# A mamba and expert layer: state products of the two heads alternated, x turned once, and the front of the kernel re-ordered

## The edit

- x, once normalised, is transposed as it is (two 128x128 transposes for a sequence, where there were four of a copy with each half twice). Both parts of a stack read the same half of the result.
- The stacks' unshifted parts of both sequences are written first, and the products for dt wait for these alone. Each convolution waits for the shifted part.
- The weights and taps go to buffers of their own and are regrouped: ten transfers instead of seven from SyncE's queue ahead of the experts' weights, and the taps all from ScalarE's queue (five transfers as before). The z weights are loaded in two halves, as are the output weights.
- GpSimd makes the taps of two groups before it makes the decay rate.
- TensorE's order: `proj_c(0)` ahead of the spreads, `conv(2, 0)` ahead of `scores_of(1)`, `proj_c(3)` ahead of `experts_input(0)`, one half step moved ahead of `squares_of(3)` and one ahead of `experts_input(1)`. The copy of the output weights on ScalarE comes earlier, and what depends on the number of half steps moves by one on ScalarE and VectorE.
- `y_of` alternates between the heads after each product.

```diff
-        uT_ps = [[bank[4 * s + d] for d in range(D)] for s in range(S)]
+        uT_ps = [bank[4 * s][:, 0:L] for s in range(S)]
...
-        mo_ps = bank[1][:, L:L + D * C].rearrange("p (d c) -> p d c", d=D)
+        mo_ps = (bank[0][:, L:L + C], bank[5][:, 0:C])
...
-            sp.dma_start(wc[:, 0, 0:4 * P], wc_d[:, 0, 0:4 * P]).then_inc(inw_in[0], 16)
-            sp.dma_start(wc[:, 0, 6 * P:10 * P], wc_d[:, 0, 6 * P:10 * P]).then_inc(taps_in[0], 16)
-            sp.dma_start(wc[:, 1, 4 * P:10 * P], wc_d[:, 1, 4 * P:10 * P]).then_inc(taps_in[1], 16)
+            halves_of = [slice(d * HALF, d * HALF + HALF) for d in range(D)]
+            for d in range(D):
+                sp.dma_start(inw[:, d, :], wc_d[:, d, P:TAPS_AT]).then_inc(inw_in[d], 16)
+            for d in range(D):
+                sp.dma_start(z_w[halves_of[d], :], wc_d[halves_of[d], d, 0:P]).then_inc(z_in, 16)
+            for d in range(D):
+                sp.dma_start(mo_sb[halves_of[d], :, :], mo_d[:, 2 * d:2 * d + 2, :]).then_inc(mo_in, 16)
...
-            pool.wait_ge(few_copied, 1)
-            pool.tensor_tensor(minus_a[:, 0:1], euler, dt_col[:, 1:2], ALU.pow).then_inc(ea_ready, 1)
-            pool.wait_ge(ea_ready, 1)
-            pool.tensor_tensor(minus_a[:, 1:2], minus_a[:, 0:1], minus, ALU.mult).then_inc(ea_ready, 1)
+                pool.tensor_tensor(wp[:, d, 2 * g:2 * g + 2, :], tap_sb[:, d, 2 * g:2 * g + 2, :],
+                                   bc(inw[:, d, g * P:g * P + P], 1, 2), ALU.mult).then_inc(wp_ready, 1)
+
             pool.wait_ge(inw_in[0], 16)
             pool.wait_ge(tap0_in, 16)
             taps_of(0, 0)
             pool.wait_ge(taps_in[0], 16)
             taps_of(0, 1)
+            pool.wait_ge(few_copied, 1)
+            pool.tensor_tensor(minus_a[:, 0:1], euler, dt_col[:, 1:2], ALU.pow).then_inc(ea_ready, 1)
+            pool.wait_ge(ea_ready, 1)
+            pool.tensor_tensor(minus_a[:, 1:2], minus_a[:, 0:1], minus, ALU.mult).then_inc(ea_ready, 1)
...
-            act.dma_start(wc[:, 0, 4 * P:6 * P], wc_d[:, 0, 4 * P:6 * P]).then_inc(tap0_in, 16)
-            act.dma_start(wc[:, 1, 0:4 * P], wc_d[:, 1, 0:4 * P]).then_inc(inw_in[1], 16)
-            act.dma_start(mo_sb[0:HALF, :, :], mo_d).then_inc(mo_in, 16)
+
+            def taps(d, a, b):
+                return act.dma_start(tap_sb[:, d, a:b, :], wc_d[:, d, TAPS_AT + a * P:TAPS_AT + b * P].rearrange("p (s c) -> p s c", s=b - a))
+
+            taps(0, 0, 2).then_inc(tap0_in, 16)
+            taps(0, 2, 6).then_inc(taps_in[0], 16)
+            taps(1, 0, 6).then_inc(taps_in[1], 16)
...
-            for s in range(S):
+            def forward_stack(s, shift):
                 act.wait_ge(uT_ready, s + 1)
-                f, T0 = stack[s][0], uT_ps[s][0]
-                act.activation(f[0:HALF, 2:2 + L], T0[0:HALF, 0:L], ACT.Copy, scale=cols[0:HALF, NWS[0]:NWS[0] + 1]).then_inc(fstack_ready, 1)
-                act.activation(f[HALF:P, 3:3 + L], T0[HALF:P, 0:L], ACT.Copy, scale=cols[HALF:P, NWS[0]:NWS[0] + 1]).then_inc(fstack_ready, 1)
+                part, at = (slice(0, HALF), slice(HALF, P))[shift], KCONV - 2 + shift
+                act.activation(stack[s][0][part, at:at + L], uT_ps[s][0:HALF, :], ACT.Copy, scale=cols[0:HALF, NWS[0]:NWS[0] + 1]).then_inc(fstack_ready, 1)
+
+            forward_stack(0, 0)
+            forward_stack(1, 0)
+            forward_stack(0, 1)
+            forward_stack(1, 1)
...
             silus_xb(0)
             silus_cz(0)
+            act.wait_ge(mo_ready, 1)
+            for d in range(D):
+                act.activation(mo_w[:, d, :], mo_ps[d], ACT.Copy, scale=cols[:, GN[d]:GN[d] + 1]).then_inc(mo_copied, 1)
...
-            act.wait_ge(mo_ready, 1)
-            act.wait_ge(dtall_ready, 1)
-            for d in range(D):
-                act.activation(mo_w[:, d, :], mo_ps[:, d, :], ACT.Copy, scale=cols[:, GN[d]:GN[d] + 1]).then_inc(mo_copied, 1)
...
-                    src = bc(xt[:, t, :].rearrange("p (d c) -> p d c", d=2), 2, 2)
-                    dve.tensor_scalar(u2[:, t, :].rearrange("p (d r c) -> p d r c", d=2, r=2), src,
-                                      mv[:, t, 0:1], factor[:, 1, t:t + 1], ALU.subtract, ALU.mult).then_inc(u_ready, 1)
-
-            def second_stack(s):
+                    dve.tensor_scalar(u[:, t, :], xt[:, t, :], mv[:, t, 0:1], factor[:, 1, t:t + 1], ALU.subtract, ALU.mult).then_inc(u_ready, 1)
+
+            def reverse_stack(s, shift):
                 dve.wait_ge(uT_ready, s + 1)
-                r, T1 = stack[s][1], uT_ps[s][1]
-                dve.tensor_scalar(r[HALF:P, 0:L], T1[HALF:P, 0:L], cols[HALF:P, NWS[1]:NWS[1] + 1], None, ALU.mult).then_inc(rstack_ready, 1)
-                dve.tensor_scalar(r[0:HALF, 0:L - 1], T1[0:HALF, 1:L], cols[0:HALF, NWS[1]:NWS[1] + 1], None, ALU.mult).then_inc(rstack_ready, 1)
+                part = (slice(HALF, P), slice(0, HALF))[shift]
+                dve.tensor_scalar(stack[s][1][part, 0:L - shift], uT_ps[s][HALF:P, shift:L], cols[HALF:P, NWS[1]:NWS[1] + 1], None, ALU.mult).then_inc(rstack_ready, 1)
...
-            second_stack(0)
-            second_stack(1)
+            reverse_stack(0, 0)
+            reverse_stack(1, 0)
+            reverse_stack(0, 1)
+            reverse_stack(1, 1)
...
-                for d in range(D):
-                    for j in range(JT):
-                        ins = pe.transpose(uT_ps[s][d][:, j * P:j * P + P], u2[:, s * JT + j, d * C:d * C + C], ident)
+                for j in range(JT):
+                    ins = pe.transpose(uT_ps[s][:, j * P:j * P + P], u[:, s * JT + j, :], ident)
                 ins.then_inc(uT_ready, 1)
 
             here = ((slice(0, HALF), 2), (slice(HALF, P), 0))
             def time_steps(s):
-                pe.wait_ge(fstack_ready, 2 * s + 2)
-                pe.wait_ge(rstack_ready, 2 * s + 2)
+                pe.wait_ge(fstack_ready, s + 1)
+                pe.wait_ge(rstack_ready, s + 1)
...
                 pe.wait_ge(wp_ready, 3 * d + g + 1)
+                pe.wait_ge((fstack_ready, rstack_ready)[d], S + s + 1)
                 pe.matmul(o, wp[:, d, 2 * g, :], st[:, near:near + L], start=True, stop=False)
                 return pe.matmul(o, wp[:, d, 2 * g + 1, :], st[:, far:far + L], start=False, stop=True)
 
             def proj_xb(u):
-                if u == U - 1:
-                    pe.wait_ge(mo_copied, D)
...
+                src, one, both = (0, 0, P) if d == 0 else (1, P, 0)
+                first = slice(0, L) if d == 0 else slice(P, LB)
+                last = slice(L, LB) if d == 0 else slice(0, P)
+
+                def head(h):
+                    return y_ps[u][HD * h:HD * h + HD, :], lmask[u][:, h, :]
+
                 for h in range(NHD):
-                    o = y_ps[u][HD * h:HD * h + HD, :]
-                    m = lmask[u][:, h, :]
-                    src, one, both = (0, 0, P) if d == 0 else (1, P, 0)
-                    m0 = m[:, 0:L] if d == 0 else m[:, P:LB]
-                    m1 = m[:, L:LB] if d == 0 else m[:, 0:P]
-                    pe.matmul(o[:, one:one + P], xdt[u][:, src, h, :], m0[:, one:one + P], start=True, stop=True)
-                    pe.matmul(o[:, both:both + P], xdt[u][:, src, h, :], m0[:, both:both + P], start=True, stop=False)
-                    ins = pe.matmul(o[:, both:both + P], xdt[u][:, 1 - src, h, :], m1, start=False, stop=True)
+                    o, m = head(h)
+                    pe.matmul(o[:, one:one + P], xdt[u][:, src, h, :], m[:, first][:, one:one + P], start=True, stop=True)
+                for h in range(NHD):
+                    o, m = head(h)
+                    pe.matmul(o[:, both:both + P], xdt[u][:, src, h, :], m[:, first][:, both:both + P], start=True, stop=False)
+                for h in range(NHD):
+                    o, m = head(h)
+                    ins = pe.matmul(o[:, both:both + P], xdt[u][:, 1 - src, h, :], m[:, last], start=False, stop=True)
...
-            proj_xb(0)
+            conv(0, 0, xb_ps[0][:, 0:L])
+            conv(0, 1, xb_ps[0][:, L:2 * L]).then_inc(xb_ready, 1)
             gates(0)
-            pe.wait_ge(mo_in, 16)
+            proj_c(0)
+            pe.wait_ge(rstack_ready, S + 1)
+            pe.wait_ge(mo_in, D * 16)
             for d in range(D):
-                ins = pe.matmul(mo_ps[:, d, :], mo_sb[0:HALF, 2 * d, :], mo_sb[0:HALF, 2 * d + 1, :], start=True, stop=True)
+                part = here[d][0]
+                ins = pe.matmul(mo_ps[d], mo_sb[part, 0, :], mo_sb[part, 1, :], start=True, stop=True)
...
             spread(1)
-            proj_c(0)
             steps_by_token()
             proj_xb(1)
             tokens_of(0)
             scores_of(0)
+            pe.wait_ge(mo_copied, D)
             proj_c(1)
             tokens_of(1)
+            conv(2, 0, xb_ps[2][:, 0:L])
             scores_of(1)
             y_of(0)
             y_of(1)
             spread(2)
             spread(3)
-            conv(2, 0, xb_ps[2][:, 0:L])
```

(41 more changed lines are left out.)

## The computation

```python
xn = _rmsnorm(x, norm_w)                      # [16, 256, 128]
x_f, x_b = xn[..., :64], xn[..., 64:]
out_f = _mamba2(x_f, f_...)                   # forward in time
out_b = flip(_mamba2(flip(x_b, 1), b_...), 1) # backward in time
x2 = x + concat([out_f, out_b], -1) @ op_w.T + op_b

def _mamba2(u, ...):
    z, xBC, dt = split(u @ in_w.T)            # 128, 384, 2 columns
    xBC = silu(conv_b + sum(xp[:, k:k + l] * conv_w[:, k] for k in range(4)))
    x, Bm, Cm = split(xBC); dt = softplus(dt + dt_bias)
    h = exp(dt * -exp(A_log)) * h + einsum('bhp,bn->bhpn', dt * x, Bm)   # scan over time, 2 heads of 64
    y = (einsum('bhpn,bn->bhp', h, Cm) + x * D) * silu(z)
    return _rmsnorm(y, gnorm_w) @ outp_w.T
```

## The kernel as it stood

| what | value |
|---|---|
| time, median of 3 runs | 144.62 us (144.51 to 144.63) |
| the profiled execution, its time and the span of its slowest core | 144.6 us, 142.9 us |
| spans of the 8 cores | 141.8 to 142.9 us |
| TensorE busy | 135.1 us, 95% of the span |
| VectorE, ScalarE, GpSimd busy | 83%, 68%, 67% |
| granted TensorE clock, mean | 1.000 |
| TensorE busy in 0 to 7 us, 7 to 14.6, 14.6 to 24, 24 to 39, 39 to 48, 48 to 62 | 5.46, 6.76, 8.78, 15.00, 8.16, 13.44 us |
| TensorE busy in 62 to 80 us, 80 to 100, 100 to 120, 120 to 143 | 18.00, 20.00, 20.00, 19.46 us |

### Profiler output for the unedited kernel

How to read it: one execution, slowest core, us unless ns; L and a number is a source line. 1 busy time by engine, 2 the same in 40 slices (tenths; PEclk the granted TensorE clock), 3 DMA queues, 4 the chain that set the end, 5 groups by cost and what they waited for, 6 DMA issues and landing times.

```text
span 142.9 us, 2587 instructions; the slowest of 8 cores (141.8 to 142.9 us)
## 1 busy us (share of the span) xinstructions
PE 135.1 (95%) x719; PEld 111.3 (78%) x719; DVE 118.4 (83%) x275; ACT 96.7 (68%) x201; POOL 96.3 (67%) x139
## 2 busy tenths in 40 slices
PE   5989989999999899999999999999999999999991
PEld 4656868889889799868877888888888888888850
DVE  2582878778759539987999999999999999999962
ACT  0458785369367885577988887777877698766530
POOL 4479173844876980067669999879878978785340
PEclk9999999999999999999999999999999999999999
DMA  5788704300653350004403333343133000000002
GB/s 87 212 203 175 275 3 119 112 0 0 159 167 91 99 146 7 0 0 121 101 0 110 115 112 114 107 108 87 41 101 110 0 0 0 0 7 0 2 2 73
DMA packets 5393, 11.32 MB, mean 79 GB/s; under 512 B 834, under 2 KB 1858, under 8 KB 5378
## 3 DMA queue, kind: packets, MB, share of 16 engines
q1 hardware_dynamic: 4592, 10.36, 26.9%
q10 hardware_dynamic: 786, 0.79, 1.9%
HBM read 10.89 MB, written 0.26 MB: 78 GB/s over the span
## 4 chain that ended last, share of the span: by engine, by line
PE 68%; DVE 14%; issue 6%; ACT 5%; POOL 4%; POOLq 1%; DVEq 0%; ACTq 0%
PE bank L955 16%; PE bank L957 15%; PE bank L956 15%; PE bank L919 4%; PE bank L965 3%; PE bank L966 3%; DVE arena L737 3%; POOL arena L416 2%; DVE arena L904 2%; PE bank L1031 1%; DVE arena L842 1%; PE bank L1054 1%; POOL h_lo L426 1%; PE bank L997 1%; PE bank L1033 1%
## 5 line engine op out<-in xcount | busy, mean ns | idle before, releaser
L364 POOL TENSOR_TENSOR w_lo<-w_stage,w_hi 128x384 fp32r<-128x384 f32 x46 | 47.4, 1042 | 25.5 <-ACT w_hi L454 24.5
L955 PE MATMUL bank<-x_hi,w_hi 128*128 128x512 f32 (+1 forms) x116 | 41.1, 355 | 0.4 <-DVE arena L737 0.3
L956 PE MATMUL bank<-x_hi,w_lo 128*128 128x512 f32 (+1 forms) x116 | 40.0, 345 | 0.0
L957 PE MATMUL bank<-x_lo,w_hi 128*128 128x512 f32 (+1 forms) x116 | 40.0, 345 | 0.0
L587 ACT ACTIVATE h_hi<-arena 128x512 fp32r<-128x512 f32 x46 | 28.6, 632 | 14.2 <-DVE arena L904 11.5
L426 POOL TENSOR_TENSOR h_lo<-arena,h_hi 128x208 fp32r<-128x208 f32 x46 | 31.6, 699 | 7.3 <-ACT h_hi L587 7.0
L904 DVE TENSOR_TENSOR arena<-arena,bank 128x512 f32<-128x512 f32 x44 | 28.7, 674 | 0.0
L883 DVE TENSOR_TENSOR h_lo<-arena,h_hi 128x304 fp32r<-128x304 f32 x46 | 28.2, 637 | 0.3 <-ACT h_hi L587 0.3
L955 PEld LDWEIGHTS bank<-x_hi,w_hi 128*128 128x128 f32 x116 | 21.9, 189 | 4.1 <-issue 1.3
L842 DVE TENSOR_TENSOR arena<-bank,arena 128x512 f32<-128x512 f32 x34 | 23.0, 677 | 1.4 <-PE bank L957 1.4
L957 PEld LDWEIGHTS bank<-x_lo,w_hi 128*128 128x128 f32 x116 | 21.9, 189 | 2.7
(11 more groups left out here) (151 smaller groups left out, 171.2 us busy)
## 6 DMA issues: line engine op xcount, KB each, us to landing
w_stage<-in_wall SPq DMA_DIRECT2D x23, 384.0 KB, 3.5
arena<-in_wc SPq DMA_DIRECT2D x2, 256.0 KB, 5.7
arena<-in_wc SPq DMA_DIRECT2D x1, 384.0 KB, 7.9
arena<-in_wc ACTq DMA_DIRECT2D x1, 256.0 KB, 6.4
arena<-in_x SPq DMA_DIRECT2D x1, 128.0 KB, 2.4
arena<-in_x ACTq DMA_DIRECT2D x1, 128.0 KB, 3.2
arena<-in_wc ACTq DMA_DIRECT2D x1, 128.0 KB, 5.2
arena<-in_mo ACTq DMA_DIRECT2D x1, 128.0 KB, 9.2
```

The costliest lines, as they stand in the source:

```text
L364: pool.tensor_tensor(w_lo[:, at], staged(i), w_hi[:, at].bitcast(F32), ALU.subtract).then_inc(wlo_ready, 1)
L955: pe.matmul(o, wk[0], hi, start=first, stop=False)
L956: pe.matmul(o, wk[1], hi, start=False, stop=False)
L957: return pe.matmul(o, wk[0], lo, start=False, stop=final)
```

## A guess before measuring

TensorE was taken to bound the kernel where the change acts. The terms summed to 3.4 to 3.9 us; about 1 us was taken off, leaving 2.7 us, so 142.0 us, with a range of 140.7 to 143.8 us.

## On the chip

Run time went down by 1.6%.

The changed kernel takes 142.25 us (median of 4 runs, 142.03 to 142.68) against 144.62 us before: ratio 0.984, 95% interval 0.9815 to 0.9864, so 2.37 us less. Measured again on two chips, it stood at 142.41 us (0.9842) and 142.31 us (0.9838). Medians and ratios here leave out executions in which the cores of a die took clearly longer at a lower granted clock.

What follows compares the result with a forecast made beforehand.

Steps and rivals of the forecast that it cites:

- TensorE's savings reach the end: TensorE, gapless from 24 to 39 and 62 to 120 us, passes earlier work to the end unless another engine holds it.
- Alternating the heads saves a slot of 0.22 us in a unit, 0.4 to 0.9 us in all, the last two units in full: State products: different output rows go in pairs, saving at least one slot in each of four units, 0.4 to 0.9 us.
- Softplus, the decays and the first spread all come 1.1 us earlier, and unit 0's third convolution goes for nothing into the gap ahead of the spread, 0.9 us more: Front: early dt products bring softplus through first spread about 1.1 us forward; a convolution in the gap saves 0.9 us.
- The idle 0.62 us ahead of the scores of unit 1 is filled by 0.43 us of convolution: Ahead of unit 1's scores: a 0.43 us convolution product fills TensorE's 0.62 us wait for ScalarE's silu.
- The half step ahead of the second experts' input covers 0.55 us: Ahead of the second experts' input: the half step moved there covers 0.55 us of waiting.
- The terms add up: Whole kernel: the gains of the separate terms were summed to 3.4 to 3.9 us.
- About 1 us is lost to ScalarE's row of work and to a full VectorE: Deduction of about 1 us: ScalarE's row brings unit 1's scores only 1.5 us earlier; VectorE nearly full behind 80 us.
- Weight pieces or taps that land late as the way to the other side: Pieces 1.4 us later stall ScalarE ahead of unit 1's silus, front's gain lost: 145.2 us; chance of slower 0.07.

## Looking back

### Why the prediction was right on the time, and which steps failed

The forecast was 142.0 us, and 142.25 us was measured, against 144.62 us before. The main cause of the gain is what the prediction named: TensorE sets the pace, and its work ahead of the experts was started earlier, shortened and moved into its idle times. Within a core the time from the small products of the dt bias to the routing transposes is 53.62 us for 56.12 where nothing holds the core up, and nothing of that is lost behind it (79.5 to 79.8 us to the end in both kernels). Taken back out of the changed kernel one at a time, TensorE's new order costs 1.07 us of that time, the early dt products 0.87 us, and the alternated heads 0.83 us. (In what follows a stretch is a time between two such named products within one core.) Several terms of the sum were off:

- *TensorE's savings reach the end.* Right. With the heads back in turn alone the kernel took 143.21 us against 142.31 us on the same chip, 0.90 us, where the stretches say 0.83.
- *Alternating the heads saves a slot of 0.22 us in a unit, 0.4 to 0.9 us in all, the last two units in full.* Right, at its upper end: 0.83 us, of which 0.28 us in the first two units, where TensorE then waits 0.24 us for VectorE, and 0.55 us in the last two.
- *Softplus, the decays and the first spread all come 1.1 us earlier, and unit 0's third convolution goes for nothing into the gap ahead of the spread, 0.9 us more.* This step failed. Softplus came 0.96 us earlier on a core that nothing held up (3.38 us behind the small products for 4.34). But TensorE's own first convolution came 0.98 us earlier too, so the gap did not grow by what softplus gained: with the convolution taken back out of it, it is 0.56 us, for 0.33 before, and the spread stands 0.63 us nearer to the first convolution. The convolution took 1.06 us of the chain there, its first product 0.63 us instead of 0.43 behind the 64-row gate products. So the spread came only 0.33 us earlier (7.30 us behind the small products for 7.64), with one convolution more done. Both together are worth about 1.2 us (0.33 and 0.86), not 2.0.
- *The idle 0.62 us ahead of the scores of unit 1 is filled by 0.43 us of convolution.* Right in kind, wrong in size: what was moved is two products, 0.86 us. With TensorE's order put back, the wait of 0.62 us was there again. This move and that of unit 0's third convolution are worth 1.07 us together, where the prediction has 0.9 and 0.43; no run parts them.
- *The half step ahead of the second experts' input covers 0.55 us.* Wrong. With the half steps back the stretch is 0.2 us shorter. Moved forward, one of them takes 0.7 us in a wait of 0.28 us and so puts off the last products of unit 3, and from about 41 to 60 us the chain runs through VectorE's mixing and norm, GpSimd, the table load of the sigmoid and the routing; a TensorE filled there only waits elsewhere (0.60 us at the logits for 0.22).
- *The terms add up.* From the changed kernel back they do: 1.07, 0.87 and 0.83 us less the 0.18 us that the half steps cost are 2.59 us, for the 2.50 us measured in all. From the kernel before they don't: with the heads alternated and TensorE's order in units 0 to 2 changed, and nothing else, it took 143.89 us, 0.79 us less than before, so the order gave nothing there. What the order wins comes back as a wait of 0.79 us for VectorE ahead of the first experts' input, where the changed kernel does unit 3's third convolution. The early dt products are not the missing part: without them alone the changed kernel is still 1.63 us shorter than the one before. That it is unit 3's convolution is argued from the wait, not shown by a run of its own.
- *About 1 us is lost to ScalarE's row of work and to a full VectorE.* The scores of unit 1 came 1.11 us earlier, not 1.5 (12.65 us behind the small products for 13.76), but TensorE did not wait for ScalarE there, since a convolution stands in the place of that wait. VectorE is busy for the whole of 80 to 100 us in both kernels, and the time behind the routing is the same, so nothing was lost to it. The deduction was of the right size for the wrong reason: it made up for the term of the gap (0.8 us too large) and that of the half step (0.75 us too large). That the forecast lies so near is luck to that extent.
- *Weight pieces or taps that land late as the way to the other side.* The first expert piece was issued 2.9 us later (7.37 us for 4.43), and ScalarE's first split still began at 16.49 us (16.87 before). The taps did bite on single cores: on one of them the first spread came 5.13 us behind the first convolution instead of 4.04. That core was the slowest of its execution, but the execution took 142.08 us, no more than others, since the core's small products had begun early (6.09 us for 6.96 at the latest elsewhere).
- *What the prediction did not have:* in the changed kernel GpSimd's tap products run while VectorE normalises sequence 1, and hold it up by 0.2 to 0.5 us on some cores. The slowest core of the profiled execution, with 54.27 us for 53.62, is one of them.

### What to carry to other kernels

Ahead of moving work into a gap on the busiest engine, subtract it from the gap: what doesn't fit delays the very instruction that the gap waited for. And ask whether the work in front of the gap moves as well, for then the gap doesn't grow. What a part is worth depends on what stands around it: the same order of TensorE was worth 1.07 us in the changed kernel and nothing in the kernel before, where a wait further down took it back. So look for the next wait behind moved work. And where the chain of waits leaves the busiest engine, filling its idle time moves the wait and not the end.

### What the runs showed of the hardware

- Two products whose outputs lie on different 64 of the 128 rows run at the same time, even when the program lists all three of one head first: in that order records of the two heads alternate at 0.06 us, with one slot of 0.22 us alone at each end. Alternated, three slots do (0.88 us of the chain for 1.09). The Trainium skill, page "TensorEngine Tiling (Array Packing)", section "Key Properties", says that different tiles can load weights and multiply in parallel; the trace agrees.
- The first full product behind products on 64 rows takes 0.63 us of the chain, others of its size 0.43 us, in both kernels. The same section of the Trainium skill says that a switch of tiling mode drains TensorE, which would fit these 0.20 us; no run changed the switches alone.
- VectorE's `tensor_scalar` within SBUF is held up by a GpSimd `tensor_tensor` of 256 columns that runs at the same time: two normalisations take 0.79 to 1.11 us on cores where they meet, and 0.60 us where they don't; with GpSimd on single columns in that time they took 0.60 us on all eight cores. VectorE's four stack writes, which read PSUM, took 1.91 or 1.92 us on all cores of the changed kernel, however much of that time GpSimd's products ran beside them. The Trainium skill, page "SBUF — State Buffer", section "Who interferes with whom", gives the rule: a GpSimd instruction and a VectorE one in a mode with two ports exclude each other for a whole instruction. An estimate by that rule is a loss of at most one tap product (0.7 to 0.8 us in these traces); measured, it is 0.2 to 0.5 us. No trace here shows whether VectorE was in such a mode.
- The same twelve warming products took 5.49 us on one core and 4.53 us on the next, in one execution, with a granted clock of 1.00 shown for both (timelines of the changed kernel's cores 0 and 1):

```profile
1.54 5.49 PE L931 MATMUL bank<-warm 128*128 128x512 f32 x12 [1.54 <-DVE warm L618]
```

```profile
1.54 4.53 PE L931 MATMUL bank<-warm 128*128 128x512 f32 x12 [1.54 <-DVE warm L618]
```

It shifts all of a core's work by up to 1 us (by 0.85 us between cores of the kernel before: the small products start at 6.11 to 6.96 us). What decides it isn't shown. Spans of whole cores are therefore a poor measure for parts of 0.2 us, and stretches between marks a good one.
